# A fused decoder layer on 8 cores: P.V by pairs of heads as float32 products on two halves of the array, and products of ones in TensorE's waits

**Profiler page.** One profiled execution on the slowest core, in us unless ns is written; L12 is line 12 of the kernel. 1 busy time (PEld: TensorE's weight loads), 2 busy tenths in 40 slices (PEclk: granted clock), 3 DMA queues, 4 the chain that ended last, 5 costly groups with the idle time before them and its releaser, 6 DMA issues.

```text
span 193.8 us, 2944 instructions; the slowest of 8 cores (188.7 to 193.8 us)
## 1 busy us (share of the span) xinstructions
PE 172.2 (89%) x1055; PEld 142.5 (74%) x1055; DVE 136.4 (70%) x259; ACT 128.1 (66%) x219; POOL 70.7 (36%) x69
## 2 busy tenths in 40 slices
PE   7789999999699999777997988999996798498992
PEld 7679999779598778455776967999985673265670
DVE  1489789992433567945574788999998956757951
ACT  4457663267555537847858679999997776459830
POOL 2850891871132593250240300000057506279200
PEclk9999999999879999997999999999999999889999
DMA  5999899999999320069866982331906999100003
GB/s 143 245 319 316 316 265 258 288 256 287 330 287 296 115 108 0 3 220 263 275 218 195 280 284 62 143 97 53 305 6 59 77 301 350 56 0 0 0 0 96
DMA packets 11918, 34.76 MB, mean 179 GB/s; under 512 B 1784, under 2 KB 3584, under 8 KB 11904
## 3 DMA queue, kind: packets, MB, share of 16 engines
q1 hardware_dynamic: 11152, 31.95, 56.9%
q10 hardware_dynamic: 752, 2.62, 4.3%
HBM read 34.08 MB, written 0.47 MB: 178 GB/s over the span
## 4 chain that ended last, share of the span: by engine, by line
PE 52%; DVE 17%; DMA 15%; ACT 6%; POOL 5%; issue 2%; SPq 1%; POOLq 0%; DVEq 0%; ACTq 0%
PE psum L69 10%; PE psum L71 10%; PE psum L70 10%; DMA w_raw<-in_w_split 9%; DMA f_raw<-in_w_ffn 6%; PE psum L1286 4%; DVE small L906 4%; PE psum L1380 4%; PE psum L1361 3%; PE psum L1189 2%; PE psum L1180 2%; PE psum L1301 2%; DVE pt_lo L910 2%; PE psum L1373 2%; DVE w_lo L763 2%
## 5 line engine op out<-in xcount | busy, mean ns | idle before, releaser
L457 POOL TENSOR_TENSOR w_lo<-w_raw,w_hi 128x1024 fp32r<-128x1024 f32 (+1 forms) x9 | 22.0, 2449 | 64.5 <-ACT w_hi L550 64.5
L550 ACT ACTIVATE w_hi<-w_raw 128x1024 fp32r<-128x1024 f32 (+2 forms) x24 | 24.4, 1020 | 17.3 <-DMA w_raw<-in_w_split 17.3
L763 DVE TENSOR_TENSOR w_lo<-w_raw,w_hi 128x1024 fp32r<-128x1024 f32 (+1 forms) x15 | 20.5, 1369 | 13.5 <-ACT w_hi L550 13.5
L69 PE MATMUL psum<-xt_hi,w_hi 128*128 128x224 f32 x64 | 18.4, 287 | 1.7 <-DVE w_lo L763 1.7
L71 PE MATMUL psum<-xt_hi,w_lo 128*128 128x224 f32 x64 | 18.3, 286 | 0.0
L70 PE MATMUL psum<-xt_lo,w_hi 128*128 128x224 f32 x64 | 18.2, 285 | 0.0
L599 ACT ACTIVATE f_raw<-f_raw 128x1024 f32<-128x1024 f32 x16 | 16.8, 1052 | 1.9 <-DMA f_raw<-in_w_ffn 1.8
L906 DVE TENSOR_REDUCE small<-psum 112x1 f32<-112x750 f32 x16 | 14.8, 933 | 2.2 <-PE psum L71 2.1
L647 ACT ACTIVATE prob<-psum,small 112x750 f32<-112x750 f32 x16 | 14.2, 886 | 3.1 <-DVE small L906 2.5
L1286 PE MATMUL psum<-idn,prob 112*125 112x112 f32 x96 | 13.5, 283 | 2.8 <-DVE pt_lo L910 1.9
L606 ACT ACTIVATE w_q<-f_raw,magic 128x1024 bf16<-128x1024 f32 x12 | 13.7, 1143 | 2.2 <-POOL f_raw L503 2.1
(11 more groups left out here) (187 smaller groups left out, 483.5 us busy)
## 6 DMA issues: line engine op xcount, KB each, us to landing
f_raw<-in_w_ffn SPq DMA_DIRECT2D x23, 512.0 KB, 5.5
w_raw<-in_w_split SPq DMA_DIRECT2D x21, 512.0 KB, 8.2
f_raw<-in_w_ffn ACTq DMA_DIRECT2D x5, 512.0 KB, 5.4
w_raw<-in_w_ffn SPq DMA_DIRECT2D x4, 512.0 KB, 9.2
tab<-in_xpos SPq DMA_DIRECT2D x2, 896.0 KB, 10.3
dmat<-pw_scr SPq DMA_DIRECT2D x1, 784.0 KB, 10.7
w_raw<-in_w_split SPq DMA_DIRECT2D x2, 384.0 KB, 5.4
ctx_raw<-in_ctx_t SPq DMA_DIRECT2D x3, 188.0 KB, 4.8
```

The source lines that it names most:

```text
L69: pe.matmul(out, l_hi, r_hi, start=start, stop=False)
L457: pool.tensor_tensor(flat(w_lo, n), flat(w_raw, n), raw(flat(w_hi, n)), ALU.subtract).then_inc(w_lo_pool, 1)
L550: act.activation(flat(w_hi, n), flat(w_raw, n), ACT.Copy).then_inc(w_hi_done, 1)
L763: dve.tensor_tensor(flat(w_lo, n), flat(w_raw, n), raw(flat(w_hi, n)), ALU.subtract).then_inc(w_lo_dve, 1)
```

**Starting point.**

- timed runs, median (lowest to highest): 204.53 us (197.27 to 206.24)
- the profiled execution's own time: 195.67 us
- span of its slowest core; spans of all cores: 193.8 us; 188.7 to 193.8
- mean granted TensorE clock, all cores: 0.970 to 0.991
- busy: PE, DVE, ACT, POOL: 172.2, 136.4, 128.1, 70.7 us
- DMA: 34.76 MB, mean 179 GB/s

**Reference program.**

```
x = x + retention(layernorm(x))                        # x: 224 x 512 per core, 8 heads
# cross attention over a context of 750 x 384, 8 heads of 64
q = (ln(x) @ Wq); k = ctx @ Wk; v = ctx @ Wv
attn = softmax(einsum('bihd,bjhd->bhij', q, k) * 64 ** -0.5)
out  = einsum('bhij,bjhd->bihd', attn, v)              # "P.V"
x = x + out @ Wo + bo
x = x + ffn(layernorm(x))                              # weights quantised to three values, hidden 2048
```

**Change tried.** P.V is one matmul of plain float32 per head and group of 125 keys, with V (64 columns) as the stationary matrix. The even head of a pair writes PSUM rows 0 to 63 and the odd head rows 64 to 127, so they use different columns of the array, and they are issued in turn. Step h of the loop now has half of a pair. V and the transposed probabilities are kept as one float32 copy each: V by ScalarE, the probabilities by VectorE (groups 0 and 2) and ScalarE (group 1), with four buffers instead of two. `o_half` and `o_add` are gone; the first two pairs are copied out of PSUM once by ScalarE, and the normalisation of the last two reads PSUM. Beside that, TensorE gets idle products of ones (128 x 128, plain float32) at eight places ahead of waits, 34 in all with both of the chunks, and the semaphore of the retention scores is now two, for even and odd heads.

```diff
-                    [("v_cat", [ST, NST, 4, 4, DK], F32R)],
+                    [("v_c", [ST, NST, 2 * KC, DK], F32), ("pad_v_c", [128, 12], F32)],
...
-                     ("pt_hi", [ST, 2, 3, 2 * T], F32R), ("pt_lo", [ST, 2, 3, 2 * T], F32R), ("o_f", [128, KC, T], F32),
+                     ("pt", [ST, PB, 3, 2 * T], F32), ("o_f", [128, KC, T], F32),
...
@@ ScalarE
-            def o_half(h):
-                act.wait_ge(o_full, 3 * h + 3)
-                here, there = slice((h % 2) * DK, (h % 2 + 1) * DK), slice((1 - h % 2) * DK, (2 - h % 2) * DK)
-                act.activation(o_tmp[here, :], P[there, out_bank(h), (h % 2) * T:(h % 2 + 1) * T], ACT.Copy).then_inc(o_tmp_done, 1)
+            def pt_copy(h, g):
+                act.wait_ge(pt_full, 3 * h + g + 1)
+                if h >= PB:
+                    act.wait_ge(o_full, 2 * ((h - PB) // 2) + 2)
+                act.activation(pt[:, h % PB, g, :], P[:ST, prob_bank(h, g), 0:2 * T], ACT.Copy).then_inc(pt_on_act, 1)
+
+            def o_copy(c):
+                act.wait_ge(o_full, 2 * c + 2)
+                act.activation(o_f[:, c, :], P[:, 7, 0:T], ACT.Copy).then_inc(o_out, 1)
...
@@ VectorE
-            def pt_split(h, g):
-                dve.wait_ge(pt_hi_done, 3 * h + g + 1)
-                dve.tensor_tensor(pt_lo[:, h % 2, g, :], P[:ST, prob_bank(h, g), 0:2 * T], raw(pt_hi[:, h % 2, g, :]), ALU.subtract).then_inc(pt_lo_done, 1)
-
-            def o_add(h):
...
+            def pt_copy(h, g):
+                dve.wait_ge(pt_full, 3 * h + g + 1)
+                if h >= PB:
+                    dve.wait_ge(o_full, 2 * ((h - PB) // 2) + 2)
+                dve.tensor_copy(pt[:, h % PB, g, :], P[:ST, prob_bank(h, g), 0:2 * T]).then_inc(pt_on_dve, 1)
...
@@ TensorE
+            def keep_clock(bank, n):
+                for _ in range(n):
+                    pe.matmul(P[:, bank, 0:128], ones[:, :], ones[:, :], start=True, stop=True)
...
@@ gate_products(u)
+                if u == 2:
+                    keep_clock(3, 6)
                 pe.wait_ge(*lo_made(n))
@@ turned_heads(u)
+                if u == 2:
+                    keep_clock(6, 4)
                 pe.wait_ge(nrm_act, 1 + u // 2)
@@ second half of the output projection of retention
                     weight_sums(0)
+                    keep_clock(6, 5)
@@ transposes(h)
+                if h == H - 1:
+                    pe.wait_ge(exp_done, 2 * h + 1)
+                    keep_clock(0, 5)
@@ P.V
-            def cross_outputs(h, parts=(0, 1)):
-                if h in range(1, H - 1) and 0 in parts:
-                    pe.wait_ge(o_sum, h)
-                o = slice((h % 2) * T, (h % 2 + 1) * T)
-                for n in parts:
-                    pt, made = ((pt_hi, pt_hi_done), (pt_lo, pt_lo_done))[n]
-                    for s in range(NST):
...
-                        m = pe.matmul(P[:, out_bank(h), o], v, pt[:, h % 2, g, (s % 2) * T:(s % 2 + 1) * T], start=n == s == 0, stop=n == 1 and s == NST - 1)
+            def cross_outputs(c, keys):
+                if c in (1, 2) and keys[0] == 0:
+                    pe.wait_ge(o_out, c)
+                for s in keys:
+                    for h in (2 * c, 2 * c + 1):
+                        pe.wait_ge(*pt_made(h, s // 2))
+                        rows = slice((h % 2) * DK, (h % 2 + 1) * DK)
+                        m = pe.matmul(P[rows, out_bank(c), 0:T], v_c[:, s, h, :], pt[:, h % PB, s // 2, (s % 2) * T:(s % 2 + 1) * T], start=s == 0, stop=s == NST - 1)
+                        if s == NST - 1:
                             m.then_inc(o_full, 1)
@@ head loop
-                if h >= 2:
-                    cross_outputs(h - 2)
+                if h >= 3:
+                    cross_outputs((h - 3) // 2, (0, 1, 2) if h % 2 else (3, 4, 5))
             transposes(H - 1)
-            cross_outputs(H - 2, (0,))
+            cross_outputs(2, (3, 4, 5))
...
-            cross_outputs(H - 2, (1,))
-            cross_outputs(H - 1)
+            cross_outputs(3, range(NST))
```

More of the change, by code:

```diff
@@ L37 @@
 SB = 4
+PB = 4
 SWAP = [i ^ 1 for i in range(32)]
@@ L146, in build @@
                     [("hq", [128, NT, HC, TT], BF16)],
-                    [("v_cat", [ST, NST, 4, 4, DK], F32R)],
+                    [("v_c", [ST, NST, 2 * KC, DK], F32), ("pad_v_c", [128, 12], F32)],
                     [("tab", [128, 4, KC, T], F32), ("qk_raw", [128, 2, 2 * T], F32), ("qk_sin", [128, 2, 2 * T], F32),
                      ("qk_cos", [128, 2, 2 * T], F32)])
-        hq, v_cat = rv["hq"], rv["v_cat"]
+        hq, v_c = rv["hq"], rv["v_c"]
         tab, qk_raw, qk_sin, qk_cos = (rv[n] for n in ("tab", "qk_raw", "qk_sin", "qk_cos"))
@@ L162, in build @@
                      ("v_f", [TT, 2, 1024], F32), ("pad_v", [TT, 2, 1024], F32), ("dmat", [TT, H, T], F32)],
-                    [("r_x", [TT, 2, H, DK], F32), ("r_b", [128, KC, T], F32), ("o_tmp", [128, T], F32)],
+                    [("r_x", [TT, 2, H, DK], F32), ("r_b", [128, KC, T], F32), ("pad_o", [128, T], F32)],
                     [("xn2", [TT, NT, D], F32), ("yt_hi", [128, KC, T], F32R), ("yt_lo", [128, KC, T], F32R),
                      ("prob", [TT, 2, 2, SC], F32),
-                     ("pt_hi", [ST, 2, 3, 2 * T], F32R), ("pt_lo", [ST, 2, 3, 2 * T], F32R), ("o_f", [128, KC, T], F32),
+                     ("pt", [ST, PB, 3, 2 * T], F32), ("o_f", [128, KC, T], F32),
                      ("pad_q", [128, 776], F32), ("q_lo", [128, KC, 2, T], F32R)])
@@ L169, in build @@
             ra[n] for n in ("xn", "s_f", "xt_hi", "xt_lo", "qk", "v_f", "dmat", "nrm"))
-        xn2, yt_hi, yt_lo, prob, pt_hi, pt_lo, o_f, q_lo, o_tmp, r_b, r_x = (
-            ra[n] for n in ("xn2", "yt_hi", "yt_lo", "prob", "pt_hi", "pt_lo", "o_f", "q_lo", "o_tmp", "r_b", "r_x"))
+        xn2, yt_hi, yt_lo, prob, pt, o_f, q_lo, r_b, r_x = (
+            ra[n] for n in ("xn2", "yt_hi", "yt_lo", "prob", "pt", "o_f", "q_lo", "r_b", "r_x"))
         h_g, cn, cr, xq_t, cout = (ra[n] for n in ("h_g", "cn", "cr", "xq_t", "cout"))
@@ L212, in build @@
             "ln_stats", "ln_var", "ln_eps", "ln_rstd", "xn_done", "xt_full", "xt_hi_done", "xt_lo_done"))
-        (c_hi_done, c_lo_done, k_full, k_hi_done, k_lo_done, bv_full, bv_hi_done, bv_lo_done) = (sem(n) for n in (
-            "c_hi_done", "c_lo_done", "k_full", "k_hi_done", "k_lo_done", "bv_full", "bv_hi_done", "bv_lo_done"))
+        (c_hi_done, c_lo_done, k_full, k_hi_done, k_lo_done, bv_full, bv_done) = (sem(n) for n in (
+            "c_hi_done", "c_lo_done", "k_full", "k_hi_done", "k_lo_done", "bv_full", "bv_done"))
         (qk_full, qk_raw_done, qk_shuf, qk_sin_done, qk_cos_done, qk_rot) = (sem(n) for n in (
             "qk_full", "qk_raw_done", "qk_shuf", "qk_sin_done", "qk_cos_done", "qk_rot"))
-        (v_full, v_done, s_full, s_mul, pv_done) = (sem(n) for n in ("v_full", "v_done", "s_full", "s_mul", "pv_done"))
+        (v_full, v_done, s_mul, pv_done) = (sem(n) for n in ("v_full", "v_done", "s_mul", "pv_done"))
+        s_full = [sem("s_full_even"), sem("s_full_odd")]
         (gn_stats, gn_var, gn_eps, gn_rstd, gn_shift, nrm_act, nrm_dve, gate_full, gate_done, t_full) = (sem(n) for n in (
@@ L225, in build @@
             "bo_in", "b_stats", "b_var", "b_eps", "b_rstd", "b_xn", "b_xbias", "b_xt_full", "b_xt_hi", "b_xt_lo", "b_q_full", "b_q_hi", "b_q_lo"))
-        (sc_full, max_done, exp_done, pt_full, pt_hi_done, pt_lo_done, o_full, o_tmp_done, o_sum) = (sem(n) for n in (
-            "sc_full", "max_done", "exp_done", "pt_full", "pt_hi_done", "pt_lo_done", "o_full", "o_tmp_done", "o_sum"))
+        (sc_full, max_done, exp_done, pt_full, pt_on_act, pt_on_dve, o_full, o_out) = (sem(n) for n in (
+            "sc_full", "max_done", "exp_done", "pt_full", "pt_on_act", "pt_on_dve", "o_full", "o_out"))
         (r_inv, r_exp, r_full, r_done, on_f, on_hi_done, on_lo_done, z_full, x2_done) = (sem(n) for n in (
@@ L281, in mix_free @@
             kind, i = MIX[at - 4]
-            return {"g": gate_done, "s": s_mul, "b": bv_lo_done, "t": g_done}[kind], i + 1
+            return {"g": gate_done, "s": s_mul, "b": bv_done, "t": g_done}[kind], i + 1
         def quantised(i):
@@ L335, in score_row, with out_bank, pt_made @@
             return P[:TT, bank:bank + 2, :].rearrange("p b n -> p (b n)")[:, 0:SC]
-        def out_bank(h):
-            return 2 if h == H - 1 else 7
+        def out_bank(c):
+            return 2 if c == KC - 1 else 7
+        def pt_made(h, g):
+            return (pt_on_act, h + 1) if g == 1 else (pt_on_dve, 2 * h + g // 2 + 1)
         def prob_bank(h, g):
@@ L575, in silu, with bv_copy @@
                 act.activation(gate[:, 2 * u:2 * u + 2, :].rearrange("p c t -> p (c t)"), P[:, mix_bank("g", u), 0:2 * T], ACT.Silu).then_inc(gate_done, 1)
-            def bv_split(s):
+            def bv_copy(s):
                 act.wait_ge(bv_full, s + 1)
```

(110 more changed lines are left out.)

**Effect.** The edit saved 1.3% of the run time.

| | |
|---|---|
| timed runs, median (lowest to highest, 4 runs) | 193.91 us (193.52 to 196.35) |
| the kernel before, timed beside it (4 runs) | 200.9 us (196.1 to 206.24) |
| ratio to the kernel before | 0.9869, 95% interval 0.9823 to 0.9916 |
| the profiled execution's own time | 194.2 us |
| busy: PE, DVE, ACT, POOL (slowest core) | 177.4, 126.2, 119.4, 70.4 us |

The ratio leaves out executions that were disturbed on one die; the medians do not, which is why they lie further apart than the ratio. The kernel is 1.3% faster, clear of noise, and half of what was forecast (5 us of 195.67, or 2.6%).

The account below looks back on a forecast made before the run. TensorE, then VectorE, was to bound the head loop, and an FFN buffer's reload the end. Savings of 3 + 3 - 1 = 5 us of 195.67 gave about 190.5 us profiled, 193 us timed, range 188.5 to 200.5.

Parts of the forecast that it names:

- the clock: At 52 and 90 us, half clock after a wait: products of ones keep the clock, each giving back about 1.5 us.
- the loop: Head loop: about 1 us from TensorE's part and about 2 us net from VectorE's last three heads, 3 us less.
- the term of about 1 us: Taken off the savings: idle products that outlast their waits, at 0.22 us each, and reloads that do not come earlier.
- The overlap of the column halves: P.V in the head loop: a pair's products overlap and take 2.3 us instead of 2.7, 0.2 us a head.
- The end and the reload: After the head loop: an FFN buffer's 11.33 us reload sets what follows, so the loop's saving comes off the end.

**Why the prediction was right in its direction and wrong in its size.**

The forecast was 5 us less, 2.6%; the measured ratio is 0.9869, 1.3% less. The timed median of 193.91 us lay near the 193 us named, but that was luck: 2.5 us of the 193 had been added because timed runs lay higher than the profiled one, and the profiled execution took 194.2 us where 190.5 had been forecast.

**Main cause.** The gains came nearly as forecast (2.9 us of 3 for the clock, and 2.4 of 3 for the loop where the rewrite of P.V. stood alone), but 18 of the 34 idle products end later than the waits they stand in, on TensorE's own path, and on some cores the FFN weights then landed too late for a TensorE that came earlier. With 16 of the 34 kept and the rest of the change as it is, the median core ended its last product at 183.17 us instead of 185.45, and the kernel's ratio was 0.981 (0.966 to 0.996); together with a later rounding of the first FFN piece it was 0.978 (0.969 to 0.987). The intervals of these ratios overlap that of the full change, so the proof is in the stages, as medians over eight cores: the key stage was 22.5 to 22.9 us in the four kernels with its nine idle products and 21.9 to 22.1 in the four without; the way to the second token transposition was 6.2 us with four idle products and 5.7 without; and in the kernels with the rewrite of P.V. the last transposes began 2.96 us after the last scores with five, and 1.74 us without. In the kernel before, which waited there for a low part of the probabilities, those five cost nothing (3.19 us with and without).

**The step that failed** is the term of about 1 us taken off for idle products that outlast their waits and for reloads that do not come earlier: it was sized too small. Idle products took 0.4 to 0.9, 0.5 and 1.2 us at those three places. Of the last 1.2 some 0.8 to 1.0 comes back before the output projection, mostly as VectorE's normalisation then runs into an addition of GpSimd (2.44 instead of 1.60 us), so the 18 cost 1.0 to 1.8 us up to there on the median core. Late loads came on top: on three of eight cores the head loop began 1.8 us later after its last query product, as a piece of FFN weights was still landing. The slowest core was one of the three. It then ran at half clock at two new places, for which the forecast had no term: its loop took 1.0 us longer than on the other cores, and its output projection 8.1 us instead of 5.7. That core got only 1.4 us shorter (193.8 to 192.4 us), and half clock also appeared at the first of these places on three of the four cores that met a late piece when the idle products alone were added to the kernel before. That kernel's ratio was 1.002: the half clock at the two old places was gone and the time with it was not won.

**The clock.** Forecast: 1.5 us each at two places, 52 and 90 us. The granted clock was 0.50 there before and is 1.00 now. The projection at 90 us, which had it on seven cores of eight, is 1.8 us shorter; the gates at 52 us had it on two cores, and gained 1.1 us in the mean over cores. This was right in sum, and these are the only places where idle products earned anything. The Trainium skill (TensorE: Matmul & The Clock Gate, HAM oscillation) says that waits inside a kernel let TensorE's clock fall back to half. The two old windows and the new falls at 114 and 155 us agree: each stands behind waits of 0.9 to 2.6 us. A wait did not always do it, as two of the three cores with the late piece kept the full clock.

**The overlap of the column halves.** Forecast: 2.3 us a pair of heads where it was 2.7. The products themselves cost what was forecast: in the rows of TensorE the records of the two heads start 7 ns apart, and the next two 0.19 us behind, so a pair of products takes 0.38 us, where one alone had been put at 0.385. What the forecast left out are the edges. Each block of six products takes 1.29 us and not 1.14, it starts 0.09 us later behind the scores than another matmul would, and the first split-float32 matmul behind it starts its successor after 0.32 us in place of 0.23. The Trainium skill (TensorEngine Tiling (Array Packing), Key Properties) says that a change of tiling mode drains TensorE. The 0.09 us ahead of the block agrees with it, as the transposes, float32 too but on the whole array, follow the scores after the usual 0.11 us. The 0.09 us behind it does not tell, as the first split-float32 matmul behind those transposes also takes 0.31 us. No run took the tiling away to show the reason. A step of the loop went from 4.78 to about 4.84 us: on TensorE, P.V. gave nothing.

**The loop.** Forecast: 3 us, by a faster TensorE and by work taken off VectorE in the last heads. With the rewrite alone, the time from the first transposed probabilities to the last transposes fell by 2.86 us (1.41 up to the last scores, 1.45 behind them). The size was near and the reason half wrong. Some 1.6 us of it are waits of TensorE for VectorE (1.37 us ahead of the last transposes and 0.54 early in the loop before, 0.34 left), and the rest is mostly moved: P.V. starts one step later, so 36 of its records stand behind the loop and not 24. Up to the output projection the rewrite alone saved 2.4 us (41.3 to 38.9) and the full change 1.9 (39.3).

**The end and the reload.** The prediction said that the end hangs on the reload of an FFN buffer and that what the loop saves comes off it. The start of the reload did move by the 3 us: from the first transposed probabilities to the end of the quantisation that frees the buffer the time was 38.3 us before, 35.3 with the full change, and 34.5 with the rewrite alone. The last five idle products delay it by 0.8 us, as ScalarE copies the last transposed probabilities just before that quantisation. In the full change, though, only one core of eight had the reload in its chain, and not the slowest. In the five other kernels with the rewrite it stood in the chain of three to five cores and took 9.1 to 12.1 us. With the five last idle products away, and with the first rounding moved, the ratio stayed at 0.987 each, with intervals of over 1% to either side, although the stage mended in each got shorter. How long a load takes differs from core to core, and the metric takes the worst of eight; no run removed the loads' own delay, so how much of the missing 1.3% is theirs is not measured.

**What to carry to other kernels.**

An idle product in a wait earns only where the trace shows the clock at half behind that wait, and it costs what it outlasts the wait by: compare its length with the shortest wait over all cores, not with the one of the slowest core, and compute it again when the same change shortens that wait. When TensorE gets ahead by 2 or 3 us, look for the next thing that was just in time, here weight pieces and the scans and roundings of them that stand in program order ahead of the critical copies; the wait that it makes can bring the half clock back at a new place. Price a block of products on parts of the array with its two edges, not only by its columns. With eight cores and the slowest as the metric, a gain on the median core need not show: here 2.3 us on the median core moved the ratio from 0.987 to 0.981, within its interval.

**What the runs showed of the hardware that had not been expected.**

- VectorE's rounding of 128 x 1024 float32 took 0.75 us alone and 2.09 us when it began inside GpSimd's memset. The timelines of VectorE and GpSimd, full change, core 4:

```profile
107.28 2.09 DVE L917 TENSOR_SCALAR f_raw<-f_raw,wq_inv 128x1024 f32<-128x1024 f32 x1 [1.06 <-DMA f_raw<-in_w_ffn]
...
107.02 1.81 POOL L512 MEMSET w_hi<- 128x2048 f32 x1 [8.62 <-PE psum L72]
```

  The memset ends at 108.83 and the rounding 0.54 us later, as if it had waited for it. The Trainium skill (SBUF — State Buffer, Who interferes with whom) says that a tensor_scalar in a two-port mode and a GpSimd instruction hold the same ports in turn, each for its whole length. This trace agrees in the main, though the 0.54 us left behind the memset are less than the 0.75 us alone.
- Plain float32 products of two heads on the two column halves of the array ran together: 0.38 us for two of 224 columns with 125 rows, and 1.29 us for a block of six with its edges, against 0.11 us for one float32r product of the kernel before.
- A VectorE multiplication of 128 x 224 float32 with both operands in SBUF took 0.39 us alone and 1.05 to 1.5 us while GpSimd added 112 x 512 float32 (the full change without its last five idle products: cores 1, 2 and 6 against the other five).
